# Latent part: order of the first loads, order of moments and normalisations, and a rotation table without its ones

## What was changed

Two constants, `identbf` and `cst`, are loaded ahead of everything on SyncE's queue and have a semaphore of their own; the six others are loaded after x tiles 4 to 7 and the second part of the table, and VectorE waits for them only before the attention. The table in memory has 64 rows instead of 128; VectorE fills the 64 partitions of ones with a memset of its own. The moments of tile t stand in front of the normalisation of tile t - 1 in the first chunk. GpSimd issues the up weights after the first spread instead of the fourth.

```diff
-    din("tab", [128, S])
+    din("tab", [64, S])
...
-        smalls = [("identbf", ident), ("capbf", cap), ("swab", swab), ("b1r", b1r), ("qbr", qbr),
-                  ("kbr", kbr), ("cst", cst), ("onesbf", onesbf)]
+        firsts = [("identbf", ident), ("cst", cst)]
+        smalls = [("capbf", cap), ("swab", swab), ("b1r", b1r), ("qbr", qbr), ("kbr", kbr), ("onesbf", onesbf)]
...
-                e.dma_start(out=tab[:, cs], in_=DT["tab"][:, cs]).then_inc(sem["tab_ld%d" % c], 16)
+                e.dma_start(out=tab[64:128, cs], in_=DT["tab"][:, cs]).then_inc(sem["tab_ld%d" % c], 16)
...
             for c in range(NC):
+                if c == 0:
+                    for name, dst in firsts:
+                        e.dma_start(out=dst[:], in_=DT[name]).then_inc(sem["first_ld"], 16)
                 for t in range(4):
                     load_x(4 * c + t)
-                if c == 0:
+                load_tab(c)
+                if c == 1:
                     for name, dst in smalls:
                         e.dma_start(out=dst[:], in_=DT[name]).then_inc(sem["const_ld"], 16)
-                load_tab(c)
...
# TensorE
-            e.wait_ge(sem["const_ld"], 16 * len(smalls))
+            e.wait_ge(sem["first_ld"], 16 * len(firsts))
...
# VectorE
-            e.wait_ge(sem["const_ld"], 16 * len(smalls))
+            e.memset(tab[0:64, :], 1.0).then_inc(sem["tab_one"], 1)
             for t in range(4):
                 e.wait_ge(sem["xa_ld%d" % t], 16)
                 moments(t, xa[t])
-                normalise(t, xa[t])
+                if t:
+                    normalise(t - 1, xa[t - 1])
+            normalise(3, xa[3])
+            e.wait_ge(sem["tab_one"], 1)
...
+            e.wait_ge(sem["const_ld"], 16 * len(smalls))
             side = 0
...
# GpSimd
-            e.wait_ge(sem["const_ld"], 16 * len(smalls))
+            e.wait_ge(sem["first_ld"], 16 * len(firsts))
             for t in range(4):
                 spread(t)
-            for w in ("wuk", "wuq", "wuv"):
-                weights(w, "w_up")
+                if t == 0:
+                    for w in ("wuk", "wuq", "wuv"):
+                        weights(w, "w_up")
```

More of the change, by code:

```diff
@@ L348, in sems @@
                 sem[n] = E(nc.semaphore(n))
-        sems("const_ld", "ones_set", "vst_set", "w_ffn", "w_wo", "w_kw", "w_vw", "w_qw", "w_ow")
+        sems("first_ld", "const_ld", "tab_one", "ones_set", "vst_set", "w_ffn", "w_wo", "w_kw", "w_vw", "w_qw", "w_ow")
         sems("ln_st", "ln_mv", "ln_ve", "ln_rstd", "xn", "t_ps", "xnT_a", "xnT_d")
@@ L1607, in host_inputs @@
     ang = (pos[:, None] * inv[None, :]).T
-    one = np.ones((64, S), np.float32)
-    d["tab"] = np.concatenate([one, np.cos(ang), np.cos(ang), -np.sin(ang), np.sin(ang)]).astype(np.float32)
+    d["tab"] = np.concatenate([np.cos(ang), np.cos(ang), -np.sin(ang), np.sin(ang)]).astype(np.float32)
     ii = np.arange(128)
```

## The program it belongs to

```python
# x: (8, 4096, 1024) float32, one batch element per core
x = x + attn_a(layernorm(x))      # latent attention, causal, 16 heads, rotary part of 32 dims
x = x + ffn(layernorm(x))         # low rank: gelu(x @ U1 @ V1 + b1) @ U2 @ V2 + b2
x = x + attn_b(layernorm(x))      # causal attention in a window of 256
x = x + ffn(layernorm(x))
# in attn_a
c_q = x @ W_DQ                    # 1024 -> 256
c_kv = x @ W_DKV                  # 1024 -> 256
Qc, Qr = c_q @ W_UQ, rope(c_q @ W_QR)
Kc, Kr = c_kv @ W_UK, rope(x @ W_KR)
V = c_kv @ W_UV
scores = clip(concat(Qc, Qr) @ concat(Kc, Kr).T, -80, 80)   # causal, / sqrt(96), softmax
```

## Baseline

| | before |
| --- | --- |
| median of 3 runs | 3084.7 us |
| the 3 runs | 3072.13, 3193.5, 3084.7 us |
| the profiled execution | 3071.88 us |
| its span on the slowest core (core 0) | 3070.3 us |
| spans of the 8 cores | 3053.4 to 3070.3 us |
| TensorE matmul busy | 2764.5 us, 90% of the span |
| VectorE / ScalarE / GpSimd busy | 58% / 66% / 24% |
| first VectorE instruction | 22.43 us |
| first latent matmul / first K matmul | 38.99 us / 59.00 us |
| first attention matmul (L684) | 166.93 us |

### Its profile

One profiled execution on the slowest core, in us unless ns is written; L12 is line 12 of the kernel. 1 busy time (PEld: TensorE's weight loads), 2 busy tenths in 40 slices (PEclk: granted clock), 3 DMA queues, 4 the chain that ended last, 5 costly groups with the idle time before them and its releaser, 6 DMA issues.

```text
span 3070.3 us, 52347 instructions; the slowest of 8 cores (3053.4 to 3070.3 us)
## 1 busy us (share of the span) xinstructions
PE 2764.5 (90%) x14752; PEld 1219.7 (40%) x14752; DVE 1770.5 (58%) x3648; ACT 2027.5 (66%) x2564; POOL 745.8 (24%) x1039
## 2 busy tenths in 40 slices
PE   4879898889898988887999998999999997699999
PEld 2433343334333433333444443444444443244444
DVE  4756676666666666654545454666666655353543
ACT  2579999999999999994454453455555553345445
POOL 2311111111111111212313121233333323263431
PEclk9999999999999999998999999999999997799999
DMA  8300000000000000531432250111111103213221
GB/s 200 110 23 6 10 6 10 6 10 6 8 6 10 6 10 6 89 104 45 84 116 102 106 148 25 37 34 32 41 32 34 32 13 78 74 47 114 107 103 76
DMA packets 73423, 161.77 MB, mean 53 GB/s; under 512 B 8640, under 2 KB 42304, under 8 KB 73024
## 3 DMA queue, kind: packets, MB, share of 16 engines
q1 hardware_dynamic: 67392, 138.50, 13.5%
q0 software_dynamic: 5760, 19.93, 4.1%
HBM read 126.02 MB, written 50.33 MB: 57 GB/s over the span
## 4 chain that ended last, share of the span: by engine, by line
PE 73%; ACT 11%; DVE 7%; issue 5%; DMA 2%; POOL 1%; ACTq 0%; SPq 0%; DVEq 0%; POOLq 0%
PE psum L684 11%; PE psum L721 10%; ACT pt L990 9%; PE psum L740 8%; PE psum L775 7%; PE psum L765 7%; PE psum L852 4%; PE psum L833 3%; PE psum L842 2%; PE psum L917 2%; PE psum L878 2%; PE psum L874 2%; PE psum L583 2%; PE psum L754 2%; PE psum L787 2%
## 5 line engine op out<-in xcount | busy, mean ns | idle before, releaser
L990 ACT ACTIVATE pt<-psum 128x1024 bf16<-128x1024 f32 (+3 forms) x1152 | 1041.4, 949 | 74.5 <-PE psum L684 62.4
L684 PE MATMUL psum<-QB,KB 128*128 128x512 bf16 (+3 forms) x2304 | 649.0, 363 | 88.3 <-ACT pt L990 77.3
L721 PE MATMUL psum<-pt,VB 128*128 128x512 bf16 (+3 forms) x2304 | 647.5, 363 | 63.1 <-DVE accs L1224 45.9
L1209 DVE TENSOR_SCALAR pt<-pt 128x1024 bf16<-128x1024 bf16 x896 | 421.6, 482 | 356.4 <-ACT pt L990 354.2
L1026 ACT ACTIVATE hid<-psum,b_s 128x512 bf16<-128x512 f32 x512 | 349.4, 688 | 352.2 <-PE psum L765 347.2
L1449 POOL TENSOR_TENSOR atn<-accs,lnd 64x512 bf16<-64x512 f32 x128 | 165.6, 1293 | 1071.8 <-ACT lnd L1003 1048.0
L1334 DVE TENSOR_REDUCE mx<-psum 128x1 f32<-128x384 f32 (+2 forms) x512 | 254.9, 539 | 230.3 <-PE psum L878 211.8
L684 PEld LDWEIGHTS psum<-QB,KB 128*128 128x128 bf16 x2304 | 183.4, 97 | 424.5 <-issue 348.8
L721 PEld LDWEIGHTS psum<-pt,VB 128*128 128x128 bf16 x2304 | 216.7, 98 | 311.2 <-issue 111.9
L1107 ACT ACTIVATE pc<-psum 128x1024 bf16<-128x1024 f32 (+2 forms) x192 | 190.2, 991 | 213.7 <-PE psum L900 213.7
L765 PE MATMUL psum<-pl,W_v 128*128 128x512 bf16 x1024 | 305.7, 381 | 4.9 <-DVE atc L1349 3.9
(11 more groups left out here) (120 smaller groups left out, 3554.9 us busy)
## 6 DMA issues: line engine op xcount, KB each, us to landing
xa<-x SPq DMA_DIRECT2D x32, 512.0 KB, 5.6
att<-aD SPq DMA_DIRECT2D x16, 1024.0 KB, 8.0
xr<-x SPq DMA_DIRECT2D x32, 512.0 KB, 8.6
x2D<-xr SPq DMA_DIRECT2D x32, 512.0 KB, 2.6
xc<-x2D SPq DMA_DIRECT2D x32, 512.0 KB, 3.8
xr<-x2D SPq DMA_DIRECT2D x32, 512.0 KB, 7.8
out<-xr SPq DMA_DIRECT2D x32, 512.0 KB, 2.7
aD<-atn SPq DMA_DIRECT2D x64, 128.0 KB, 1.9
```

Source lines behind the costliest of these rows:

```text
L684: ins = e.matmul(bank((g % 2) * 2 + h, o, 512), KB[s][h][:, u * 128:u * 128 + 128], QB[s][h][:, c * 512 + o:c * 512 + 512], start=True, st ...
L721: ins = e.matmul(bank(4 + h, o, 512), VB[p // 2 % 2][:, vo + h * 64:vo + h * 64 + 128], pt[(g - LAG) % 6][:, h * 512 + o:h * 512 + 512], s ...
L990: e.activation(out=pt[g % 6][:].rearrange("p (h j) -> p h j", h=2)[:, :, o:512], in_=psum[:, (g % 2) * 1024:(g % 2) * 1024 + 1024] .rearra ...
L1209: e.tensor_scalar(out=pg, in0=pg, scalar1=P_HI, scalar2=P_LO, op0=ALU.min, op1=ALU.max).then_inc(sem["pt_rdy"], 1)
```

## On the chip

Change in run time: -0.51%.

| | before | after |
| --- | --- | --- |
| median, measured side by side | 3085.96 us (17 runs) | 3074.14 us (17 runs) |
| lowest run | 3070.65 us | 3060.69 us |
| ratio after / before | | 0.9949, 95% interval 0.9929 to 0.9969 |
| span of the profiled execution, slowest core | 3070.3 us | 3060.9 us |
| mean of the 8 cores' spans in it | 3062.0 us | 3052.6 us |

By this measurement the change makes the kernel faster by 0.5%, 0.3 to 0.7%. Both kernels have runs in which one die went at a lower clock, and the ratio leaves out only the slowest of them. Eight of the 17 runs before lie at 3084.57 to 3088.34 us and three of the changed kernel's near 3074 us, which may make the ratio look better than it is.

A forecast was written before the change was run, and what follows sets the result against it. It took the first 60 us as bound by transfers and their issue order, then TensorE. An earlier first key matmul takes 14 us from 3071.9, about 3058 us; the higher median made it 3061 us, 8 times in 10 within 3048 to 3081.

The forecast's parts named there:

- the sum: Whole kernel: 3071.9 us of the profiled run minus 14, about 3058 us, raised to 3061 us for the higher median before.
- the 3 us: Whole kernel: the step from about 3058 us to the stated 3061 us, because the median before was higher.
- VectorE's start: Start-up: VectorE starts when x tile 0 has landed, estimated at 13 to 15 us, 7 to 9 us earlier.
- The first K: First key matmul of the latent part: expected at about 45 us, 14 us earlier.
- the bytes needed before the last up weight: Start-up: latent weights, eight to twelve x tiles and 2 MB of up weights, about 8 to 9.5 MB, 42 to 49 us.
- an order of requests changes which bytes come first, not how many come: Start-up transfers: moving requests forward makes no bytes faster.
- transfers are saturated: Start-up: the first 62 us carried 12.43 MB at 200 GB/s, taken as saturated.
- what those 59 us lose is kept to the end: After 59.00 us: chunks follow one another in TensorE's time, so the start-up's loss lasts; 14 us gain carried through.
- The interleaving: First chunk's layernorms: moments ahead of the previous tile's normalisation hide about 1.1 us of waiting for rstd per tile.
- The halved table: Rotation table loads: halved transfers save 0.13 MB a chunk, under 1 us each.
- The fill of ones: VectorE at start-up: costs some microseconds while VectorE waits anyway.
- The strongest rival: Start-up: early weights delay x tiles 1 to 7, latent matmuls start no earlier, later chunks wait for inputs; about 3090 us.

## Afterwards

### Why the prediction was right

**The outcome.** The prediction was 3061 us in 3048 to 3081, and no change by 2%; measured were 3074.14 us and a ratio of 0.9949 (again: 0.9966). The median of the changed kernel lies 11.8 us above its own profiled execution of 3062.39 us, as that of the kernel before lies 14.1 us above the 3071.88 us from which the sum began. The sum added 3 us for that. Against the profiled execution the 3061 us are off by 1.4 us only, and part of this is luck: the gain was put at 14 us and was about 10, and the 3 us, meant for the higher median, made up for most of the difference.

**The main cause.** The kernel gets faster because the first K matmul of the latent part starts at 42.9 us instead of 56.5 (mean of the cores) and TensorE, which sets the pace from there on, keeps most of what it won: the attention starts at 153.9 us instead of 164.8, and the cores' spans end 9.3 to 9.4 us earlier on the mean in two measurements. The time was lost to three gates, that is, to three things that had to land before TensorE could go on, and all three were asked for later than they could have been. (1) The up weights were issued behind four layernorms; issuing them after the first, with nothing else changed, brought the attention from 164.8 to 158.1 us. (2) The layernorms waited for the last of eight constants; loading the two that are needed first, with nothing else changed, brought it to 159.9 us. (3) The six other constants stood ahead of x tiles 4 to 7; putting them back into the changed kernel cost 2.8 us (156.6 instead of 153.8). The gains of the single parts don't add up, since each alone runs into the next gate: (1) and (2) together gave 157.5 us.

**VectorE's start.** Predicted 7 to 9 us earlier, at 13 to 15 us, from the median landing of the x tiles; it was 10.6 us earlier, at 11.1. The median was of sixteen tiles, most of them in saturated transfers, while tile 0 was issued at 1.97 us and its moments began at 10.46 us on core 0. The miss mattered little, because the tiles behind it paced the layernorms: on core 0 VectorE waited 5.0, 3.3, 1.1 and 2.4 us for tiles 0 to 3.

**The first K: nearly the right time, by another gate.** The prediction added up the bytes needed before the last up weight, 8 to 9.5 MB at 200 GB/s, read 42 to 49 us from that (the division gives 40 to 47.5; the stated range needs a start at about 1.5 us, which the sum doesn't name) and put the first K at about 45 us, 14 us earlier. The first K came 13.6 us earlier on the mean of the cores; core 0, from whose rows the sum was made, had 42.21 us instead of 59.00. But the bytes were not what it waited for. On core 0 the last up weight had landed at 38.1 us, when 7.47 MB had been moved and VectorE had begun six x tiles, not eight to twelve. The first K started 4 us after that, when TensorE was through with the first chunk's latent matmuls (30.00 to 41.24 us) and the two transposed tiles behind them. That the time agrees to 3 us is therefore in part chance.

That an order of requests changes which bytes come first, not how many come, holds up to 42.2 us: 8.41 MB before, 8.42 MB after. That transfers are saturated does not hold throughout: the kernel before left the DMA engines at a share of 0.59 from 30 to 40 us on core 0, where the changed kernel has 1.00. The Trainium skill, on the page "DMA: Bandwidth & Descriptors" in the section on queues, rings and completion order, says that each SDMA engine goes round robin, packet by packet, over the queue rows that have work. This case's trace agrees: from 13 to 38 us, with the up weights (and two biases behind them) in GpSimd's queue and the x tiles and small constants in SyncE's, core 0 moved 820 packets of the one and 864 of the other. In engine time the shares were not equal, 64.2% to 37.9% (as the view gives them, over 100% together). Without the early weights the first latent matmuls start 2.6 us earlier.

**The step that was mis-sized: "what those 59 us lose is kept to the end".** The loss is kept, but not all that was won at the first K arrived: 13.6 us there, 10.8 at the start of the attention. On core 0 the second chunk's latent matmuls followed the first K by 4.8 us before and by 7.5 us now, since they wait for x tile 7, which shares the engines with the up weights and lands at 42.2 us. With the up weights issued after the fourth layernorm again and all else as changed, VectorE took up tile 7 at 32.18 us without a wait, and from the first K to the attention it is 108.3 us, as before the change, and not 111.1. So this term was 14 in the sum, 10.8 at the start of the attention and about 10 in the time.

**Terms of the sum that were nothing, or were missing.** The interleaving was said to hide 1.1 us a tile; without it the kernel started its attention at 153.5 us, no later. It hid waits in front of a transfer that came later still. The halved table was put at under 1 us a part; loading the ones again cost 1.0 us in all at the start of the attention, and nothing that the run times show. The fill of ones took 3.47 us on core 0 from 1.98 us on, before x tile 0 was there: it cost nothing, as said. The place of the six other constants wasn't in the sum at all, though it carries 2.8 of the 10.8 us: the prediction looked at when the constants land and not at what stands behind them in the queue.

**The strongest rival.** It said that early weights delay x tiles 1 to 7, so that the latent matmuls start no earlier and later chunks wait for inputs. The delay is real, 2.6 us at the first latent matmul, but that matmul still came 7.7 us earlier than before (30.6 instead of 38.2), because VectorE had won 10.6 us. The second chunk did wait for its input, x tile 7, and that is the 2.8 us lost between the first K and the attention.

### What to carry to other kernels

When the transfers of a start-up are saturated, the order of requests is the schedule: list what the first heavy consumer needs, on every queue, and see which transfer of the chain is asked for behind something that isn't needed yet. Small loads count by their place, not by their bytes: with six constants of 0.15 MB in all in front of it, VectorE began x tile 4 at 42.31 us instead of 30.36 on core 0, and the attention started 2.8 us later. And try such moves together: each alone met the next gate, and a kernel with two of the three would have shown two thirds of the gain, an interleaving that looked useful none.

### What the runs showed of the hardware

An issue on SyncE can take much longer when transfers are already waiting. The same two kinds of issue in the changed kernel on core 0, at the start and later:

```profile
1.06 0.39 SPq L451 DMA_DIRECT2D ident<-identbf  x1
...
9.28 3.42 SPq L457 DMA_DIRECT2D swab_s<-swab  x1
...
20.45 0.67 SPq L457 DMA_DIRECT2D kb_s<-kbr  x1
21.16 12.26 SPq L457 DMA_DIRECT2D ones_s<-onesbf  x1
```

0.39 us for the 32 KB of `identbf`, 12.26 us for the 32 KB of `onesbf`. In the kernel before the issue of `onesbf` took 4.64 us, and the part of the table and the x tiles behind it were issued only at 12.39 and 14.85 us. So a queue's entries are held up on the side of the issuing engine too, and SyncE's x tiles 8 to 11 weren't issued before 33.54 us. The weights on GpSimd's queue have a part in it: the issue of `onesbf` took 11.25 to 12.86 us on the eight cores of the changed kernel, and 3.00 to 3.40 us with the up weights late again, where it was over before they were asked for. It isn't the same for every issue, for `kbr` just ahead took 0.67 us. What limits the issue (entries, packets or bytes) no run here separates. The Trainium skill, on the page "Perfetto Trace Analysis" in the section on the DMA instruction of SyncE, says that the profiler's span of such an instruction leaves out the movement of the data; no run here shows what the 12.26 us consist of.

TensorE's granted clock fell in the stretch with its long wait. By windows of core 0 (us, then busy time of PE, PEld, DVE, ACT and POOL, granted clock, DMA share, GB/s), before and then after:

```profile
50.00:60.00 10.00, 1.00 (x4) 0.48 (x5) 0.67 (x1) 1.56 (x2) 1.26 (x1) 0.77 1.03 207
```

```profile
40.00:50.00 10.00, 7.07 (x53) 4.54 (x53) 7.58 (x13) 5.80 (x9) 3.72 (x5) 0.83 0.97 278
```

Before, after 9.0 us without a matmul, the two matmuls of the first K took 1.01 us; after the change, where no such wait stands before them, the same two took 0.59 us. The low stretch has only moved to the waits behind them, which x tile 7 causes. The granted clock does not tell everything: it reads 1.00 from 30 to 40 us after the change, yet the first 16 latent matmuls there took 6.06 us and the next group of the same shape, from 35.90 us on, 3.62 us. Before, the first 16 took 4.92 us; so they take 1.1 us longer after the change, and no run shows why.
